# Later loads of x and the residual, an earlier weight piece and a later root in a gated attention and FFN kernel

## The chip, the cores and the metric

The kernel runs on one core of a Trainium2 chip. The metric is the device time of one execution in microseconds. The core has a matrix engine (TensorE, PE in the views), a vector engine (VectorE, DVE), a scalar engine (ScalarE, ACT), GpSimd (POOL) and SyncE (SP), which only issues transfers. Each works through its own instruction stream and waits on semaphores for the others. Transfers run on 16 DMA engines; here SP issues most of them and POOL issues those of the integer weights, which are converted to float16 on the way.

## What is computed

The reference, cut to what matters (B = 4, S = 512, H = 512, D = 128, FF = 1792):

```python
xn = (x - mean(x)) / sqrt(var(x) + 1e-5)                  # over the last axis
q, k, v = split(xn @ Wqkv + bqkv, 3)                      # each B x S x 128
attn = softmax(q @ k.T / sqrt(128)) @ v @ Wo + bo
gate = xn @ (gate_t * gate_s[:, None]).T                  # weights in {-1, 0, 1}
up = xn @ (up_t * up_s[:, None]).T
y = (silu(gate) * up) @ (down_t * down_s[:, None]).T
out = x + attn * silu(y)
```

## The kernel before

**Tiling.** Each of the four batches is 512 rows, held as four tiles of 128. The FFN's 1792 columns are cut into 14 chunks (FC) of 128 (`gate_chunk(b, c)`), the weights gate_w and up_w into 7 pieces (WP) of 256 columns, so piece k holds chunks 2k and 2k + 1. To keep float32 accuracy, activations are split into a high and a low float16 part, and each product of the two runs as several float16 matmuls.

**Batch 0.** The program of every engine is written out by hand. TensorE's order in batch 0 is: transposes of xn and chunks 0 and 1, then chunks 2 and 3, `project_qk(0)`, chunk 4, `scores(0)`, chunks 5 to 7, `project_v(0)`, chunks 8 and 9, `probs_times_v(0)`, chunk 10, `project_o(0)`, chunk 11, the next batch's q and k, chunk 12, its v, chunk 13, and the down projection. Later batches have a like order. Ahead of an even chunk of batch 0 TensorE waits for the piece (`gu_loaded`, L1063).

**A chunk on the other engines.** ACT takes the tanh of the gate (L455), DVE makes gate_act (L731) and hidden (L737), ACT takes the high part (L460), POOL the low part hid_lo (L351). Between the chunks stands the softmax of the batch: row maxima (L692) on DVE, exponentials on ACT, `invert_sum` and `scale_probs` on DVE (L701, L705), `take_probs_hi` on ACT (L433), `take_probs_lo` on DVE (L713), transposes by SP (L274, L276). `probs_times_v` waits for these and for qkv_lo (L341, POOL), its first matmul is L1030. `evacuate_o` on ACT and `split_o` on DVE (L719 oT_hi, L721 oT_lo) follow, and `project_o` reads oT_hi in L1047 and L1048 and oT_lo in L1050.

**The next batch's layernorm.** x of batch b lies in half b % 2 of x_both. `layernorm_stats` (L588) reads it, `layernorm_variance` does four aggregates (L594), var_eps (L605) and a first guess of the inverse root (L608), `layernorm_newton` three Newton steps in ten small instructions (L616 to L625) of 128 x 4 elements. Its result is used by `layernorm_apply(1, ...)`, which stands behind take_probs_lo(0, 3).

**Queues.** SP issues in this order: x of batch 0; wqkv and wo, when the first two chunks' weights are there; x of batch 1 behind piece 1; two rows (bo, down_s); x of batch 2; then per batch the residual (`load_x_out`), the transposes of probs (`turn_probs`) and of the next xn (`turn_xn`), and the stores. POOL issues the weights of chunks 0 and 1, piece 1, and then one piece behind each of its first hid_lo operations: piece c + 2 behind hid_lo of chunk c.

Of the kernel before, what the change touches and what calls it, by code (L numbers as in the profile page):

```python
# [24 lines left out]
def gated_attention_ffn(nc, x, wqkv, bqkv, wo, bo, gate_t, up_t, down_t, gate_s, up_s, down_s, out):  # L25
# [16 lines left out]
    WP = FF // PF  # L42
# [7 lines left out]
    with ExitStack() as ctx:  # L50
# [194 lines left out]
        @block.sync  # L245
        def _(sp):
            def load_x(b):
                for t in range(TT):

                    if b == 2 and t == 0:  # L250
                        sp.wait_ge(xt_full, 2)
                    elif b > 2:
                        sp.wait_ge(xrows_lo_made, (b - 3) * TT + (t + 1))
                    sp.dma_start(x_sb(b)[:, t, :], x_tiles[b, t]).then_inc(x_loaded[b % 2][t], 16)

            def turn_xn(b):

                if b >= 2:
                    sp.wait_ge(up_full, (b - 1) * FC)
                for t in range(TT):  # L260
                    cols = bass.ts(t, P)
                    sp.wait_ge(xrows_hi_made, (b - 1) * TT + (t + 1))
                    sp.dma_start_transpose(xn_hi[:, b % 2, :, cols], xn_rows_hi[:, t, :]).then_inc(xhi_turned[t], 16)
                    sp.wait_ge(xrows_lo_made, (b - 1) * TT + (t + 1))
                    sp.dma_start_transpose(xn_lo[:, b % 2, :, cols], xn_rows_lo[:, t, :]).then_inc(xlo_turned[t], 16)

            def turn_probs(b):

                if b >= 1:
                    sp.wait_ge(out_made, b * PC)  # L270
                for t in range(TT):
                    cols = bass.ts(t, P)
                    sp.wait_ge(probs_hi_made, b * TT + (t + 1))
                    sp.dma_start_transpose(pt_hi[:, :, cols], probs_hi[:, t, :]).then_inc(phi_turned[t], 16)  # L274
                    sp.wait_ge(probs_lo_made, b * TT + (t + 1))
                    sp.dma_start_transpose(pt_lo[:, :, cols], probs_lo[:, t, :]).then_inc(plo_turned[t], 16)  # L276

            def load_x_out(b):
                for t in range(TT):
                    if b >= 1:  # L280
                        sp.wait_ge(out_stored[t], b * STORES[t])
                    sp.dma_start(x_out[:, t, :], x_tiles[b, t]).then_inc(xout_loaded[t], 16)

            def store_group(b):
                for n, (t, lo, hi) in enumerate(PIECES):
                    sp.wait_ge(out_made, b * PC + (n + 1))
                    sp.dma_start(out_tiles[b, t][:, lo:hi], x_out[:, t, lo:hi]).then_inc(out_stored[t], 16)

            load_x(0)

            sp.wait_ge(first_gate_loaded[1], 16)
            sp.wait_ge(first_up_loaded[1], 16)
            for n in range(2):
                sp.dma_start(wqkv_sb[:, bass.ts(n, HC // 2)], wqkv_rows[:, bass.ts(n, HC // 2)]).then_inc(
                    wqkv_loaded[n], 16)
            sp.dma_start(wo_sb[:], wo).then_inc(wo_loaded, 16)
            sp.wait_ge(gu_loaded[1], 32)
            load_x(1)
            sp.dma_start(bo_row[:], bo.to_broadcast([P, H])).then_inc(rows_loaded, 16)
            sp.dma_start(half_down_s[:], down_s.to_broadcast([P, H])).then_inc(rows_loaded, 16)  # L300
            load_x(2)
            for b in range(B):
                load_x_out(b)
                turn_probs(b)
                if b + 1 < B:
                    turn_xn(b + 1)
                if b == 1:
                    load_x(3)
                store_group(b)
            for t in range(TT):  # L310
                sp.wait_ge(out_stored[t], B * STORES[t])

        @block.gpsimd
        def _(pool):
            nc.gpsimd.memset(identity[:], 0.0).then_inc(identity_made, 1)
            nc.gpsimd.memset(ones[:], 1.0).then_inc(ones_made, 1)
            pool.wait_ge(identity_made, 1)
            nc.gpsimd.affine_select(out=identity[:], in_=identity[:], compare_op=ALU.not_equal, fill=1.0,
                                    base=0, pattern=[[-1, P]], channel_multiplier=1).then_inc(identity_made, 1)


            def load_gate_up(k):
                for w, rows in ((gate_w, gate_rows), (up_w, up_rows)):
                    pool.dma_start(w[:, :, bass.ts(k, PF)], rows[:, :, bass.ts(k, PF)]).then_inc(gu_loaded[k], 16)

            def load_down(q):
                pool.dma_start(down_w[:, :, bass.ts(q, H // B)],
                               down_t[q].rearrange("p (c h) -> p c h", c=FC)).then_inc(down_loaded, 16)

            def take_rows_lo(b, tiles=range(TT)):  # L330
                for t in tiles:
                    pool.wait_ge(xrows_hi_made, (b - 1) * TT + (t + 1))
                    if b >= 2:
                        pool.wait_ge(xlo_turned[t], (b - 1) * 16)
                    nc.gpsimd.tensor_tensor(xn_rows_lo[:, t, :], x_sb(b)[:, t, :], xn_rows_hi[:, t, :],
                                            ALU.subtract).then_inc(xrows_lo_made, 1)

            def take_qkv_lo(b, names):
                for n in names:
                    pool.wait_ge(qkv_hi_made, b * 3 + (n + 1))  # L340
                    nc.gpsimd.tensor_tensor(qkv_lo[:, n, :], qkv_f32[:, n, :], qkv_hi[:, n, :],  # L341
                                            ALU.subtract).then_inc(qkv_lo_made, 1)

            def add_bo(b):
                for t in range(HT):
                    pool.wait_ge(attn_read, b * HT + (t + 1))
                    nc.gpsimd.tensor_tensor(attn[:, t, :], attn[:, t, :], bo_row[:], ALU.add).then_inc(attn_made, 1)

            def take_hidden_lo(b, c):
                pool.wait_ge(hi_made, b * FC + (c + 1))  # L350
                nc.gpsimd.tensor_tensor(hid_lo[:, c, :], hidden[:, c % 2, :], hid_hi[:, c, :],  # L351
                                        ALU.subtract).then_inc(lo_made, 1)

            pool.wait_ge(x_loaded[0][1], 16)
            for c in range(2):
                cols = bass.ts(c, P)
                pool.dma_start(gate_w[:, :, cols], gate_rows[:, :, cols]).then_inc(first_gate_loaded[c], 16)  # L357
                pool.dma_start(up_w[:, :, cols], up_rows[:, :, cols]).then_inc(first_up_loaded[c], 16)
            load_gate_up(1)
            for b in range(B):  # L360
                for c in range(FC):
                    take_hidden_lo(b, c)
                    if b == 0 and c == 3:
                        take_qkv_lo(0, range(0, 2))
                    if b == 0 and c + 2 < WP:
                        load_gate_up(c + 2)
                    if b == 0 and c == 6:
                        take_rows_lo(1, range(0, HT))
                    if b == 0 and c == 7:
                        take_qkv_lo(0, range(2, 3))  # L370
                        take_rows_lo(1, range(HT, TT))
                    if b == 0 and 7 <= c < 7 + B:
                        load_down(c - 7)
                    if c == (10 if b == 0 else 6):
                        if b == 0:
                            pool.wait_ge(rows_loaded, 32)
                        add_bo(b)
                    if c == (11 if b == 0 else 7) and b + 1 < B:
                        take_qkv_lo(b + 1, range(0, 2))
                    if c == (12 if b == 0 else 8) and b + 1 < B:  # L380
                        take_qkv_lo(b + 1, range(2, 3))
                if b + 2 < B:
                    take_rows_lo(b + 2)
# [200 lines left out]
        def _(dve):  # L584
# [13 lines left out]
            def layernorm_newton(b):  # L598
                for k in range(9):
                    rsqrt_step(ln_step, (b - 1) * LN_STEPS + 4 + k, k, slice(0, TT))  # L600
# [243 lines left out]
            take_qkv_hi(0, 0)  # L844
            take_qkv_hi(0, 1)
            layernorm_stats(1)
            layernorm_variance(1)
            layernorm_newton(1)
            gate_chunk(0, 4)
            dve.wait_ge(norm_step, NORM_STEPS + 2)  # L850
            row_maximum(0, 0)
# [7 lines left out]
            invert_sum(0, 0)  # L859
            scale_probs(0, 0)  # L860
            gate_chunk(0, 5)
            take_probs_lo(0, 0)
            invert_sum(0, 1)
            scale_probs(0, 1)
# [352 lines left out]
```

## Time and profile before

| | |
|---|---|
| median of 3 runs | 373.12 us (372.99 to 374.02) |
| profiled execution | 372.34 us |
| its span | 370.5 us |
| TensorE busy | 364.1 us, 98% |
| DVE, ACT, POOL busy | 216.4, 138.1, 121.2 us |

The span is what the trace covers; the execution's time has 1.8 us more. Views show times from the span's start. An engine's time is busy, or idle with the event that ended the idle time. Matmuls are pipelined: the end that the trace gives to one lies behind the start of the next, so distances on TensorE are best taken from start to start.

### The profile page before, as it was taken

To read this page: it belongs to the slowest core of one execution; us is meant where nothing else is said; L and a number is where in the kernel's file an instruction comes from. 1 tells how busy PE (TensorE), PEld (TensorE's weight loads), DVE (VectorE), ACT (ScalarE), POOL (GpSimd) and SP (SyncE) were. 2 spreads that over 40 slices of the span, in tenths; PEclk is the share of its full clock that TensorE was granted. 3 is DMA by queue.
4 is the path that set the end of the run, shared out by engine and by line. 5 is a ranking of instruction groups with operands and counts; after the bars stand their busy time and mean duration, and the time that the engine had idled before them with its cause. 6 is when DMAs were issued, how large, how long until landed. Compare 5 with 4: busy or idle time off the path is not lost.

```text
span 370.5 us, 5457 instructions
## 1 busy us (share of the span) xinstructions
PE 364.1 (98%) x2108; PEld 191.0 (52%) x2108; DVE 216.4 (58%) x455; ACT 138.1 (37%) x241; POOL 121.2 (33%) x115
## 2 busy tenths in 40 slices
PE   8998999999999999999999999999999999999996
PEld 8843464464474444644456444464447444444445
DVE  6678877667566654377657655334256665443336
ACT  2563755324116443333212744333211654334101
POOL 6058449728001235332600234333200123433100
PEclk9999999999999999999999999999999999999999
DMA  8999967920114443000003443000001440000011
GB/s 158 256 301 203 122 100 107 181 27 1 39 67 137 99 99 129 0 3 0 28 30 127 103 100 70 2 1 2 0 30 71 141 97 5 2 0 1 2 57 57
DMA packets 55641, 27.37 MB, mean 74 GB/s; under 512 B 41408, under 2 KB 49600, under 8 KB 55616
## 3 DMA queue, kind: packets, MB, share of 16 engines
q1 hardware_dynamic: 39504, 21.51, 21.7%
q0 software_dynamic: 15680, 5.51, 13.1%
q8 instruction: 16, 0.26, 0.3%
q10 hardware_dynamic: 432, 0.02, 0.1%
q14 instruction: 9, 0.07, 0.1%
HBM read 20.99 MB, written 4.19 MB: 68 GB/s over the span
## 4 chain that ended last, share of the span: by engine, by line
PE 90%; DMA 6%; POOL 1%; ACT 1%; DVE 0%; issue 0%; SPq 0%; DVEq 0%
PE psum L947 54%; PE psum L1092 26%; DMA up_w<-in_up_t 4%; PE psum L964 3%; DMA wqkv_sb<-in_wqkv 2%; PE psum L969 1%; PE psum L1048 1%; PE psum L1047 1%; PE psum L1036 1%; PE psum L1031 1%; PE psum L1030 1%; PE psum L1050 1%; DMA x_both<-in_x 1%; POOL gate_w L357 0%; POOL hid_lo L351 0%; ACT probs L478 0%
## 5 line engine op out<-in xcount | busy, mean ns | idle before, releaser
L351 POOL TENSOR_TENSOR hid_lo<-hidden,hid_hi 128x512 f16<-128x512 f32 x56 | 65.5, 1169 | 206.5 <-ACT hid_hi L460 206.3
L1092 PE MATMUL psum<-down_w,hid_hi 128*128 128x512 f16 (+2 forms) x336 | 88.8, 308 | 0.0
L1092 PE MATMUL psum<-down_w,hid_lo 128*128 128x512 f16 (+2 forms) x336 | 88.4, 308 | 0.0
L947 PE MATMUL psum<-xn_hi,gate_w 128*128 128x512 f16 x216 | 81.9, 379 | 1.7 <-DMA up_w<-in_up_t 1.7
L947 PE MATMUL psum<-xn_lo,gate_w 128*128 128x512 f16 x216 | 81.9, 379 | 0.0
L947 PE MATMUL psum<-xn_lo,up_w 128*128 128x512 f16 x216 | 81.9, 379 | 0.0
L947 PE MATMUL psum<-xn_hi,up_w 128*128 128x512 f16 x216 | 81.9, 379 | 0.0
L460 ACT ACTIVATE hid_hi<-hidden 128x512 f16<-128x512 f32 x56 | 35.2, 628 | 92.0 <-DVE hidden L737 92.0
L731 DVE SCALAR_TENSOR_TENSOR gate_act<-gate_act,psum 128x512 f32<-128x512 f32 x56 | 38.4, 685 | 51.3 <-ACT gate_act L455 51.1
L737 DVE SCALAR_TENSOR_TENSOR hidden<-gate_act,hid_scale,psum 128x512 f32<-128x512 f32 x56 | 41.9, 748 | 10.7 <-PE psum L947 9.5
L455 ACT ACTIVATE gate_act<-psum,tanh_scale 128x512 f32<-128x512 f32 x56 | 38.0, 679 | 24.6 <-PE psum L947 24.6
L1092 PEld LDWEIGHTS psum<-down_w,hid_hi 128*128 128x128 f16 x336 | 32.9, 98 | 20.9
L1092 PEld LDWEIGHTS psum<-down_w,hid_lo 128*128 128x128 f16 x336 | 32.9, 98 | 20.9
L465 ACT ACTIVATE probs<-probs 128x512 f32<-128x512 f32 (+2 forms) x24 | 11.7, 488 | 75.2 <-DVE probs L746 75.2
L947 PEld LDWEIGHTS psum<-xn_hi,gate_w 128*128 128x128 f16 x216 | 21.1, 98 | 27.2 <-DMA up_w<-in_up_t 2.2
L746 DVE TENSOR_TENSOR probs<-psum,half_down_s 128x512 f32<-128x512 f32 (+2 forms) x24 | 12.3, 512 | 37.9 <-PE psum L1092 37.4
L947 PEld LDWEIGHTS psum<-xn_hi,up_w 128*128 128x128 f16 x216 | 21.2, 98 | 25.4
L947 PEld LDWEIGHTS psum<-xn_lo,up_w 128*128 128x128 f16 x216 | 21.1, 98 | 25.4
L947 PEld LDWEIGHTS psum<-xn_lo,gate_w 128*128 128x128 f16 x216 | 21.1, 98 | 24.1
L688 DVE CAST qkv_hi<-wqkv_sb 128x512 f16<-128x512 f32 x12 | 9.0, 758 | 22.3 <-ACT wqkv_sb L401 13.6
L341 POOL TENSOR_TENSOR qkv_lo<-wqkv_sb,qkv_hi 128x512 f16<-128x512 f32 x12 | 14.3, 1198 | 12.6 <-DVE qkv_hi L688 12.6
L713 DVE SCALAR_TENSOR_TENSOR probs_lo<-probs,probs_scale,probs_hi 128x512 f16<-128x512 f32 x16 | 12.3, 771 | 7.1 <-DVE probs_scale L705 4.1
(136 smaller groups left out, 404.6 us busy)
## 6 DMA issues: line engine op xcount, KB each, us to landing
x_both<-in_x SPq DMA_DIRECT2D x16, 256.0 KB, 4.2
x_out<-in_x SPq DMA_DIRECT2D x16, 256.0 KB, 4.1
out<-x_out SPq DMA_DIRECT2D x12, 256.0 KB, 2.0
down_w<-in_down_t POOLq DMA_DIRECT2D x4, 448.0 KB, 8.4
gate_w<-in_gate_t POOLq DMA_DIRECT2D x6, 256.0 KB, 6.0
up_w<-in_up_t POOLq DMA_DIRECT2D x6, 256.0 KB, 7.5
wqkv_sb<-in_wqkv SPq DMA_DIRECT2D x2, 384.0 KB, 5.0
out<-x_out SPq DMA_DIRECT2D x4, 128.0 KB, 1.7
```

The lines of the kernel that those rows point to most:

```text
L341: nc.gpsimd.tensor_tensor(qkv_lo[:, n, :], qkv_f32[:, n, :], qkv_hi[:, n, :], ALU.subtract).then_inc(qkv_lo_made, 1)
L351: nc.gpsimd.tensor_tensor(hid_lo[:, c, :], hidden[:, c % 2, :], hid_hi[:, c, :], ALU.subtract).then_inc(lo_made, 1)
L455: nc.scalar.activation(gate_act[:, c % 2, :], gate_bank(c), ACT.Tanh, scale=tanh_scale[:, c:c + 1]).then_inc(gtanh_made, 1)
L460: nc.scalar.activation(hid_hi[:, c, :], hidden[:, c % 2, :], ACT.Copy).then_inc(hi_made, 1)
L465: nc.scalar.activation(y_tanh[:, n % 2, lo:hi], half_y[:, n % 2, lo:hi], ACT.Tanh).then_inc(ytanh_made, 1)
L713: nc.vector.scalar_tensor_tensor(out=probs_lo[:, t, :], in0=probs[:, t, :], scalar=probs_scale[:, t:t + 1], in1=probs_hi[:, t, :], op0=ALU ...
L731: nc.vector.scalar_tensor_tensor(out=gate_act[:, c % 2, :], in0=gate_act[:, c % 2, :], scalar=1.0, in1=gate_bank(c), op0=ALU.add, op1=ALU. ...
L737: nc.vector.scalar_tensor_tensor(out=hidden[:, c % 2, :], in0=gate_act[:, c % 2, :], scalar=hid_scale[:, c:c + 1], in1=up_bank(c), op0=ALU ...
L746: nc.vector.tensor_tensor(half_y[:, n % 2, lo:hi], down_bank(n, lo, hi), half_down_s[:, lo:hi], ALU.mult).then_inc(halfy_made, 1)
L947: last = nc.tensor.matmul(out, stationary, moving, start=(n == 0), stop=(n == len(terms) - 1))
L964: nc.tensor.matmul(bank, w[:, j, cols], xn_hi[:, b % 2, j, :], start=(j == 0 and w is wqkv_hi), stop=False)
L1092: last = nc.tensor.matmul(down_bank(n, lo, hi), half[:, c, bass.ts(t, P)], down_w[:, c, lo:hi], start=(c == 0 and half is hid_hi), stop=(c ...
```

## The change

Four edits, in the streams of three engines:

- SP waits for piece 3 of the weights (`gu_loaded[3]`) before it issues x of batch 2, and with it everything behind in its queue, the residual of batch 0 first.
- POOL issues piece 2 not behind hid_lo of chunk 0 but ahead of it, once wo has landed.
- Pieces 3 to 6 move one chunk forward in POOL's stream: piece c + 3 stands behind hid_lo of chunk c.
- DVE computes variance and root for batch 1 behind chunk 5 instead of ahead of chunk 4. The statistics stay.

```diff
@@ -298,6 +298,8 @@
             load_x(1)
             sp.dma_start(bo_row[:], bo.to_broadcast([P, H])).then_inc(rows_loaded, 16)
             sp.dma_start(half_down_s[:], down_s.to_broadcast([P, H])).then_inc(rows_loaded, 16)
+
+            sp.wait_ge(gu_loaded[3], 32)
             load_x(2)
             for b in range(B):
                 load_x_out(b)
@@ -357,13 +359,15 @@
             load_gate_up(1)
+            pool.wait_ge(wo_loaded, 16)
+            load_gate_up(2)
             for b in range(B):
                 for c in range(FC):
                     take_hidden_lo(b, c)
                     if b == 0 and c == 3:
                         take_qkv_lo(0, range(0, 2))
-                    if b == 0 and c + 2 < WP:
-                        load_gate_up(c + 2)
+                    if b == 0 and c + 3 < WP:
+                        load_gate_up(c + 3)
@@ -844,8 +848,6 @@
             layernorm_stats(1)
-            layernorm_variance(1)
-            layernorm_newton(1)
             gate_chunk(0, 4)
@@ -859,6 +861,8 @@
             gate_chunk(0, 5)
+            layernorm_variance(1)
+            layernorm_newton(1)
             take_probs_lo(0, 0)
```

Line numbers of the changed kernel are higher by 2 inside the stream of POOL and by 4 behind it.

DVE in batch 0, before: from the statistics of batch 1 to the row maxima, the root between the statistics and chunk 4.

```order
L588 BN_STATS stats<-x_both 128x6 x4
L594 BN_AGGR mean_var<-stats 128x2 x4
L605 TENSOR_SCALAR var_eps<-mean_var 128x4
L608 TENSOR_SCALAR rs_y<-var_eps 128x4
L617 TENSOR_TENSOR rs_t<-rs_y 128x4
L620 SCALAR_TENSOR_TENSOR rs_u<-rs_t,var_eps 128x4
...
L625 SCALAR_TENSOR_TENSOR rstd<-rs_u,rs_scaled 128x4
L731 SCALAR_TENSOR_TENSOR gate_act<-gate_act,psum 128x512
L737 SCALAR_TENSOR_TENSOR hidden<-gate_act,hid_scale,psum 128x512
L692 TENSOR_REDUCE row_max<-psum 128x1
```

The same engine now, from chunk 5 on; ahead of it the statistics are followed at once by chunk 4.

```order
L735 SCALAR_TENSOR_TENSOR gate_act<-gate_act,psum 128x512
L741 SCALAR_TENSOR_TENSOR hidden<-gate_act,hid_scale,psum 128x512
L598 BN_AGGR mean_var<-stats 128x2 x4
L609 TENSOR_SCALAR var_eps<-mean_var 128x4
L612 TENSOR_SCALAR rs_y<-var_eps 128x4
L621 TENSOR_TENSOR rs_t<-rs_y 128x4
L624 SCALAR_TENSOR_TENSOR rs_u<-rs_t,var_eps 128x4
...
L629 SCALAR_TENSOR_TENSOR rstd<-rs_u,rs_scaled 128x4
L717 SCALAR_TENSOR_TENSOR probs_lo<-probs,probs_scale,probs_hi 128x512
```

The 16 small instructions moved from between statistics and chunk 4 to between chunk 5 and take_probs_lo(0, 0).

POOL now, from piece 1 to the second hid_lo; before, the first L353 (then L351) stood right behind piece 1, and the pair behind the wait was piece 2's, issued behind it.

```order
L326 DMA gate_w<-in_gate_t 128x4x256
L326 DMA up_w<-in_up_t 128x4x256
L326 DMA gate_w<-in_gate_t 128x4x256 [waits wo_loaded]
L326 DMA up_w<-in_up_t 128x4x256
L353 TENSOR_TENSOR hid_lo<-hidden,hid_hi 128x512 [waits hi_made]
L326 DMA gate_w<-in_gate_t 128x4x256
L326 DMA up_w<-in_up_t 128x4x256
L353 TENSOR_TENSOR hid_lo<-hidden,hid_hi 128x512 [waits hi_made]
```

Piece 2 moved ahead of the first hid_lo, and the pair behind that one is now piece 3.

## Rows read from the trace of the kernel before

**Rows 1.** Page: busy us (share) x instructions; granted TensorE clock in 40 slices.

```profile
PE 364.1 (98%) x2108; PEld 191.0 (52%) x2108; DVE 216.4 (58%) x455; ACT 138.1 (37%) x241; POOL 121.2 (33%) x115
...
PEclk9999999999999999999999999999999999999999
```

**Rows 2.** Waits of TensorE: who waited for whom, us in total, times, longest.

```profile
PE psum L947 <- DMA up_w<-in_up_t: 1.7, 1, 1.7
```

**Rows 3.** Timeline of TensorE, batch 0: start, us, instruction, [idle before <-releaser].

```profile
29.14 1.89 PE L969 MATMUL psum<-xn_lo,wqkv_hi 128*128 128x512 f16 x8
32.71 0.39 PE L947 MATMUL psum<-xn_hi,gate_w 128*128 128x512 f16 x1 [1.68 <-DMA up_w<-in_up_t]
...
42.00 0.38 PE L947 MATMUL psum<-xn_lo,up_w 128*128 128x512 f16 x1
...
58.71 0.38 PE L1030 MATMUL psum<-pt_sb,qkv_hi 128*128 128x512 f16 x1
...
65.19 0.38 PE L1050 MATMUL psum<-wo_hi,oT_lo 128*128 128x512 f16 x1
```

**Rows 4.** Tiles up_w, then wo_sb: time from issue to landing.

```profile
DMA to landing us min/median/max: 4.2/5.9/10.9
...
DMA to landing us min/median/max: 5.8/5.8/5.8
```

**Rows 5.** Timeline of SP's queue, batch 0.

```profile
12.30 0.47 SPq L296 DMA_DIRECT2D wo_sb<-in_wo  x1
...
20.39 3.18 SPq L282 DMA_DIRECT2D x_out<-in_x  x4
43.11 1.30 SPq L274 DMA_TRANSPOSE pt_sb<-probs_hi  x1
```

**Rows 6.** Timeline of POOL, batch 0, and the last row of batch 1.

```profile
19.85 1.16 POOL L351 TENSOR_TENSOR hid_lo<-hidden,hid_hi 128x512 f16<-128x512 f32 x1 [10.85 <-ACT hid_hi L460]
...
21.73 0.75 POOL L324 DMA_DIRECT2D up_w<-in_up_t  x1
...
44.45 1.15 POOL L351 TENSOR_TENSOR hid_lo<-hidden,hid_hi 128x512 f16<-128x512 f32 x1 [2.40 <-ACT hid_hi L460]
...
55.68 1.39 POOL L341 TENSOR_TENSOR qkv_lo<-wqkv_sb,qkv_hi 128x512 f16<-128x512 f32 x1 [0.36 <-DVE qkv_hi L688]
...
168.69 1.16 POOL L351 TENSOR_TENSOR hid_lo<-hidden,hid_hi 128x512 f16<-128x512 f32 x1 [2.00 <-ACT hid_hi L460]
```

**Rows 7.** Timeline of DVE, batch 0, and the last two rows of batch 1.

```profile
34.67 0.38 DVE L594 BATCH_NORM_AGGREGATE mean_var<-stats 128x2 f32<-128x6 f32 x4
...
35.49 0.16 DVE L617 TENSOR_TENSOR rs_t<-rs_y 128x4 f32<-128x4 f32 x1
...
37.22 0.68 DVE L731 SCALAR_TENSOR_TENSOR gate_act<-gate_act,psum 128x512 f32<-128x512 f32 x1
...
42.96 0.75 DVE L737 SCALAR_TENSOR_TENSOR hidden<-gate_act,hid_scale,psum 128x512 f32<-128x512 f32 x1
43.62 0.74 DVE L713 SCALAR_TENSOR_TENSOR probs_lo<-probs,probs_scale,probs_hi 128x512 f16<-128x512 f32 x1
...
63.33 0.69 DVE L721 TENSOR_TENSOR oT_lo<-wo_sb,oT_hi 128x512 f16<-128x512 f32 x1
...
167.20 0.75 DVE L737 SCALAR_TENSOR_TENSOR hidden<-gate_act,hid_scale,psum 128x512 f32<-128x512 f32 x1 [0.38 <-PE psum L947]
...
168.85 1.02 DVE L625 SCALAR_TENSOR_TENSOR rs_y<-rs_u,rs_y 128x4 f32<-128x4 f32 x1
```

**Rows 8.** Waits between 42 and 65 us: all of DVE, one of ACT.

```profile
DVE gate_act L731 <- ACT gate_act L455: 2.8, 3, 1.3
DVE probs_lo L713 <- ACT probs_hi L433: 1.3, 2, 0.9
DVE qkv_hi L688 <- ACT wqkv_sb L411: 1.2, 1, 1.2
...
ACT probs_hi L433 <- DVE probs_scale L705: 0.8, 2, 0.5
```

## The prediction

> **What bounds the kernel now.** I read the busy table first, then the waits by engine, then the timelines of the first 70 us. The reader should see in [rows 1] that TensorE is busy for 364.1 of 370.5 us, and always at 2.4 GHz (the clock row shows full speed in every slice). So the span is TensorE's work plus the few places where it stands still. [rows 2] shows the only one inside the program that has a DMA behind it: before L947 it waits 1.7 us for a piece of up_w. The other idle time is at the start and behind the last matmul, and the change touches neither. [rows 3] gives the place: chunk 4 of batch 0, whose first matmul starts at 32.71. A matmul with 512 columns starts every 0.216 us, so the eight of L969 that began at 29.14 let the next one start at 29.14 + 8 x 0.216 = 30.87. The stall is therefore worth 32.71 - 30.87 = 1.84 us, start to start, a little more than the 1.7 us of the wait view (the view lets the last matmul run to its modelled end). That is the ceiling of the gain: 0.49% of 373.12. The profiled execution took 372.34 us, its span 370.5 and 1.8 us around it; the median of the runs is 0.78 us above it. I make the sum on the trace and carry the difference over to the median.
>
> **Piece 2 of the weights (chunks 4 and 5) is issued earlier.** It has to be in place at 30.87. The wo load is issued at 12.30 and lands 5.8 us later [rows 4, 5], at 18.1. POOL has nothing to do before its first hid_lo at 19.85 [rows 6], so it can issue both halves there, 0.75 us each as at 21.73, the second at about 18.9. A half of up_w landed 4.2 us after its issue at best, 5.9 in the middle and 10.9 at worst, the last being this very piece with x of batch 2 and the residual queued around it [rows 4]. That bounds the landing between 18.9 + 4.2 = 23.1 and 18.9 + 10.9 = 29.8. Both ends are before 30.87, so I take the stall of chunk 4 as gone. POOL is free again at about 19.7, just before its hid_lo at 19.85: cost nothing, and a few tenths there hit nobody, since that operation frees a buffer that DVE wants back only with chunk 2. Pieces 3 to 6 keep the places in POOL's queue that pieces 2 to 5 had, each one chunk earlier than its own, so none is later than before.
>
> **x of batch 2 and the residual wait for piece 3.** Piece 3 is issued behind the first hid_lo, its second half at about 21.7. With the bounds above it lands between 25.9 and 32.6. Behind the wait SP has eight issues queued; the last four took 3.18 us [rows 5], so eight are done in at most 6.4 us, at 39 at the latest. Behind them stands the first transpose of probs, issued at 43.11 before. It is ready perhaps 2.5 us earlier now, at 40.6. So the added wait costs SP nothing. x of batch 2 is read first by the statistics behind project_o of batch 0, whose first L1050 starts at 65.19 [rows 3], and the residual later still. Issued at 39 and landed 10 us later, both would be there. Cost zero.
>
> **The roots move: the part that decides.** Before, DVE ran the aggregates and the root of batch 1 from 34.67 to 37.22 and only then took chunk 4 [rows 7]: 2.55 us. Now chunk 4 can be taken at 34.67, when its tanh is there (chunk 4's gate is full at about 30.87 + 8 x 0.216 = 32.6), the row maxima come 2.5 us earlier, and the 2.55 us stand behind chunk 5. Up to that point the total of DVE's work is the same. So take_probs_lo(0, 0), which started at 43.62, would start at the same time, but for two costs.
>
> First, chunk 5's hidden now waits for TensorE. DVE would be ready at 42.96 - 2.55 = 40.41. The last up matmul of the chunk starts at 42.00 - 1.84 = 40.16 and runs 0.38 [rows 3], so hidden starts at about 40.6: 0.2 us lost.
>
> Second, POOL. Its hid_lo of the same chunk starts 168.69 - 167.20 = 1.49 us after hidden starts [rows 6, 7]; before, the pair at 42.96 and 44.45 has the same distance. For chunk 5 it started at 44.45, behind take_probs_lo(0, 0), where nothing was in its way. Now the root stands there: the step of L617, 0.82 us behind the first aggregate and so 1.48 us behind hidden's start, meets it to a hundredth. What such a meeting costs is shown by one row of batch 1: L625 at 168.85, 0.16 us behind the start of a hid_lo of 1.16 us, took 1.02 us instead of the 0.16 to 0.17 that a step of four columns takes elsewhere, and ended with POOL's operation [rows 6, 7]. That is a loss of 0.85. A step that meets it right at its start loses almost all of POOL's 1.16: 1.0. I take 0.95. The Trainium skill ("SBUF — State Buffer", section "Who interferes with whom") says that a VectorE instruction with two inputs in SBUF and a GpSimd instruction that reads SBUF share one port pair, and that whoever issues first keeps it for the whole instruction. By that rule the loss would be the rest of POOL's instruction, about 1.0 here and 0.99 at the row; the row has 0.85, and the sum goes by the rows. The rule speaks against this change, for the root's steps are just such instructions, and take_probs_lo, which stood there before, was over in time.
>
> So the softmax chain of batch 0 is late by 0.2 + 0.95 = 1.15 us from take_probs_lo(0, 0) on. Bounds: 0.2 without the meeting, 1.2 with the longest.
>
> **Who waits for that chain.** From scale_probs(0, 1) to the split of O, DVE and ACT hand work to each other: [rows 8] shows DVE idle for ACT and ACT idle for DVE, and in that stretch DVE never for TensorE. A slip in it stays in it. Its slack against TensorE before: qkv_lo of v ends at 55.68 + 1.39 = 57.07 and L1030 starts at 58.71, slack 1.64; oT_lo ends at 63.33 + 0.69 = 64.02 and the first L1050 starts at 65.19, slack 1.17. TensorE needs some 0.05 us between the event and the start, as at 32.71, so the narrowest slack is 1.12. TensorE now comes 1.84 earlier and the chain 1.15 later. It stalls in L1030 first (57.07 + 1.15 + 0.05 = 58.27 against an arrival at 56.87) and again in project_o. The first L1050 starts at 64.02 + 1.15 + 0.05 = 65.22 instead of 65.19.
>
> **Sum:** the 1.84 us taken away before chunk 4 are paid back by waits in probs_times_v and project_o, and TensorE leaves project_o 0.03 us late. Behind it nothing changes: the next projection waits for transposes issued by SP up to 5 us before their use. Profiled time 372.4, median 373.12 + 0.03, with the slip rounded up for the second meeting of L617 and POOL: **373.2 us**.
>
> **Rivals.**
> Full gain: the chain is not late and TensorE does not catch up with it. It would need 0.7 us less chain than before (1.84 - 1.12), for which I see only shorter waits of ACT. Against it: the rows of the split of O. 373.12 - 1.84 = 371.3. Chance 0.10.
>
> No meeting: POOL's hid_lo of chunk 5 falls between steps or behind the root, because ACT comes to hid_hi later. The slip is 0.2, the gain 1.12 - 0.2 = 0.9: 372.2. For it: hundredths decide the order at the start of POOL's operation. Against it: POOL's operation spans about six steps of 0.2 us, so one of them meets it wherever it starts within the root. Chance 0.15.
>
> Slower: a second instruction of the later chain is caught by a POOL operation, such as a take_probs_lo of batch 0 or a later root step. Price again 0.85 to 1.0: slip 2.1, TensorE leaves project_o 1.0 us late, 374.1. It decides from a slip of 1.12 on; each tenth above is a tenth in the span. Against it: hid_lo of the later chunks shifts with the chain, so old distances stay. Chance 0.10.
>
> The change doesn't do what it says: piece 2 still lands after 30.87, because the wo load or the piece is slower. As the chain binds anyway, the time stays near 373.1. Chance 0.05.
>
> Forecast: chance 0.60.
>
> **How the numbers follow.** A measurement of this kernel tells about 0.3% from no change, that is 1.12 us: 372.0 to 374.2. The forecast and the failed prefetch lie within. The full gain lies below; of the case without a meeting, centred on 372.2, a third falls below 372.0: 0.10 + 0.05 = 0.15 for faster. Of the slower rival, centred on 374.1, about half lies above 374.2, with a little for what I haven't seen: 0.07. The rest, 0.78, is no change. The range from 372.0 to 374.2 leaves out the full gain and the outer parts of two rivals.
>
> **What the profile of the changed kernel would show.** Right: no idle time before chunk 4, chunk 4's first matmul at 30.9; hidden of chunk 5 at 40.6; one step of the root at 42 of about 1 us; take_probs_lo(0, 0) at 44.8; idle time of TensorE before L1034 (the old L1030) of about 1.4 us and smaller stalls in project_o; its last stationary oT_lo at the time of before. Wrong: a stall that stays before chunk 4, no long step in the root, or TensorE going from 32 to 85 without idle time, which would make the time 371.3. An idle time of TensorE after project_o, or the transposes of probs queued behind the late loads, would mean that SP's queue was mispriced.

## The result, and the profile after

The changed kernel takes 374.19 us in the median of 21 runs (372.98 to 375.72), the kernel before 373.12 in as many (371.36 to 374.8). The ratio is 1.0033, with a 95% interval of 1.0019 to 1.0047: 0.7 to 1.75 us slower. The forecast was 373.2, no change. The upper end of its range, 374.2, lies 0.01 us above the median, but a loss was measured where none was forecast: the interval leaves out no change.

Page and waits of TensorE, the changed kernel (they answer to [rows 1] and [rows 2]; line numbers are higher by 4, inside POOL's stream by 2):

```profile
PE 365.6 (98%) x2108; PEld 191.7 (51%) x2108; DVE 217.9 (58%) x455; ACT 137.9 (37%) x241; POOL 121.1 (32%) x115
...
PE psum L951 <- DVE gate_act L735: 1.2, 1, 1.2
...
PE psum L1034 <- POOL qkv_lo L343: 1.1, 1, 1.1
PE psum L951 <- ACT probs L430: 0.5, 1, 0.5
```

The DMA's line is gone and three others took its place. One belongs to the start (before chunk 2, on DVE, because wqkv landed late: ACT could first read it at 17.91 us, in the profile of before at 15.75); two belong to the softmax chain of batch 0: `project_v` waits for the fourth exponential, `probs_times_v` for qkv_lo.

Timeline of TensorE, the changed kernel (answers to [rows 3]; the first row is the first matmuls of `project_qk(0)`):

```profile
27.84 1.03 PE L968 MATMUL psum<-xn_hi,wqkv_hi 128*128 128x512 f16 x4
...
33.02 0.38 PE L951 MATMUL psum<-xn_hi,gate_w 128*128 128x512 f16 x1
...
60.91 0.39 PE L1034 MATMUL psum<-pt_sb,qkv_hi 128*128 128x512 f16 x1 [1.08 <-POOL qkv_lo L343]
...
67.86 0.39 PE L1054 MATMUL psum<-wo_hi,oT_lo 128*128 128x512 f16 x1
```

Chunk 4 starts without idle time, 5.18 us behind `project_qk(0)`. TensorE then loses it in `project_v`, `probs_times_v` and `project_o`. Its first oT_lo matmul starts 67.86 - 27.84 = 40.02 us behind the start of `project_qk(0)`; in the profile of before it was 65.19 - 25.68 = 39.51 (25.68 is where the same row stands in the timeline of before). I use this distance below, because the start-up ahead of it differs from one execution to the next.

Timeline of DVE, the changed kernel (answers to [rows 7]):

```profile
33.16 2.16 DVE L692 CAST qkv_hi<-wqkv_sb 128x512 f16<-128x512 f32 x2 [1.53 <-ACT wqkv_sb L405]
35.24 2.46 DVE L592 BATCH_NORM_STATS2 stats<-x_both 128x6 f32<-128x512 f32 x4
...
43.34 0.75 DVE L741 SCALAR_TENSOR_TENSOR hidden<-gate_act,hid_scale,psum 128x512 f32<-128x512 f32 x1
...
44.82 0.16 DVE L621 TENSOR_TENSOR rs_t<-rs_y 128x4 f32<-128x4 f32 x1
45.02 1.01 DVE L624 SCALAR_TENSOR_TENSOR rs_u<-rs_t,var_eps 128x4 f32<-128x4 f32 x1
...
47.40 0.75 DVE L717 SCALAR_TENSOR_TENSOR probs_lo<-probs,probs_scale,probs_hi 128x512 f16<-128x512 f32 x1
```

And of POOL beside it:

```profile
33.88 1.15 POOL L343 TENSOR_TENSOR qkv_lo<-wqkv_sb,qkv_hi 128x512 f16<-128x512 f32 x1 [0.36 <-DVE qkv_hi L692]
...
44.83 1.18 POOL L353 TENSOR_TENSOR hid_lo<-hidden,hid_hi 128x512 f16<-128x512 f32 x1 [3.87 <-ACT hid_hi L464]
```

The forecast meeting is there: hid_lo starts 44.83 - 43.34 = 1.49 us behind hidden. The step of L621 that the forecast had in its way (then L617) starts 0.01 us ahead of it and takes its usual 0.16; the next one, L624, is the one that meets it and takes 1.01 us, 0.85 more than its usual 0.16. But there is a second meeting that the forecast didn't have: two casts of qkv_hi take 2.16 us. In the profile of before they took 1.25:

```profile
31.01 1.25 DVE L688 CAST qkv_hi<-wqkv_sb 128x512 f16<-128x512 f32 x2 [1.27 <-ACT wqkv_sb L401]
...
32.00 2.38 POOL L341 TENSOR_TENSOR qkv_lo<-wqkv_sb,qkv_hi 128x512 f16<-128x512 f32 x2 [0.36 <-DVE qkv_hi L688]
```

The row puts both casts together; one by one, the second started at 33.94 in the changed kernel, 0.06 behind the start of POOL's qkv_lo, and took 1.38 us, and in the profile of before at 31.84, 0.16 ahead of it, and took 0.41.

### The profile page after: what moved, and what is told of

Same layout as the page of the kernel before. It is cut to its first block, busy times and chain, and to the rows that moved or that the text cites. A ratio compares the mean times of both kernels' runs of the same rounds, so it can differ in the third digit from the quotient of the medians.

```text
span 373.2 us, 5458 instructions
## 1 busy us (share of the span) xinstructions
PE 365.6 (98%) x2108; PEld 191.7 (51%) x2108; DVE 217.9 (58%) x455; ACT 137.9 (37%) x241; POOL 121.1 (32%) x115
## 4 chain that ended last, share of the span: by engine, by line
PE 87%; DVE 5%; DMA 4%; ACT 1%; POOL 1%; issue 1%; SPq 0%; DVEq 0%
PE psum L951 50%; PE psum L1096 26%; PE psum L968 4%; PE psum L973 2%; DMA wqkv_sb<-in_wqkv 2%; DMA up_w<-in_up_t 1%; PE psum L1054 1%; PE psum L1034 1%; PE psum L1051 1%; PE psum L1052 1%; PE psum L1040 1%; PE psum L1035 1%; DVE gate_act L735 1%; DMA x_both<-in_x 1%; DVE row_max L696 1%
## 5 line engine op out<-in xcount | busy, mean ns | idle before, releaser
L353 POOL TENSOR_TENSOR hid_lo<-hidden,hid_hi 128x512 f16<-128x512 f32 x56 | 65.4, 1168 | 198.2 <-ACT hid_hi L464 198.0
L735 DVE SCALAR_TENSOR_TENSOR gate_act<-gate_act,psum 128x512 f32<-128x512 f32 x56 | 38.4, 685 | 52.3 <-ACT gate_act L459 52.2
L1096 PEld LDWEIGHTS psum<-down_w,hid_lo 128*128 128x128 f16 x336 | 32.9, 98 | 20.9
L692 DVE CAST qkv_hi<-wqkv_sb 128x512 f16<-128x512 f32 x12 | 9.8, 816 | 22.7 <-ACT wqkv_sb L405 13.9
```

Source lines behind the costliest of these rows:

```text
L735: nc.vector.scalar_tensor_tensor(out=gate_act[:, c % 2, :], in0=gate_act[:, c % 2, :], scalar=1.0, in1=gate_bank(c), op0=ALU.add, op1=ALU. ...
L1096: last = nc.tensor.matmul(down_bank(n, lo, hi), half[:, c, bass.ts(t, P)], down_w[:, c, lo:hi], start=(c == 0 and half is hid_hi), stop=(c ...
```

## The experiments

Theories at stake: the root behind chunk 5 lengthens a chain without slack (A); the moved transfers cost time (B). Two more ask where the whole microsecond comes from: the stall in the first profile of before was unusually long (A1), or it is always there and the second meeting makes the difference (A2). Each time below is the median beside that of the kernel before in the same session, which was 373.1 to 373.4.

**The loads alone.** The root back at its old place, loads as changed:

```diff
             layernorm_stats(1)
+            layernorm_variance(1)
+            layernorm_newton(1)
             gate_chunk(0, 4)
...
             gate_chunk(0, 5)
-            layernorm_variance(1)
-            layernorm_newton(1)
             take_probs_lo(0, 0)
```

> The changed kernel with the root of batch 1 back at its old place, ahead of chunk 4; the loads as changed. Theory A (the root behind chunk 5 lengthens the DVE and ACT chain of batch 0's softmax, which has no slack left; the loads do what they should): the stall of up to 1.84 us before chunk 4 goes, the chain keeps its old place, TensorE gains up to the chain's slack of 1.12 us: 0.2 to 1.1 us faster than before, 1.2 to 2.2 faster than the changed kernel. Theory B (the later or earlier transfers cost time, the root is innocent): as slow as the changed kernel, about 1 us slower than before.

373.51 us against 373.28, ratio 1.0009 (0.9988 to 1.003). With all transfers moved the kernel is not measurably slower than before, but the interval goes up to 1.003; it takes the next experiment, where the loss comes without any moved transfer, and the early statistics further down, where the same transfers go with a gain, to put B out. A's gain isn't there either. Timeline and waits of TensorE:

```profile
26.79 1.03 PE L968 MATMUL psum<-xn_hi,wqkv_hi 128*128 128x512 f16 x4
...
65.19 0.39 PE L1054 MATMUL psum<-wo_hi,oT_lo 128*128 128x512 f16 x1
...
PE psum L968 <- DMA xn_hi<-xn_rows_hi: 0.6, 1, 0.6
```

The distance is 38.40, that is 1.11 us less than 39.51: the slack of 1.12 us, to a hundredth (in this profile the casts took 1.25). But 0.6 of it is lost again before `project_qk(1)`, to a transpose of xn.

**The root alone.** The kernel before with only the root moved:

```diff
             layernorm_stats(1)
-            layernorm_variance(1)
-            layernorm_newton(1)
             gate_chunk(0, 4)
...
             gate_chunk(0, 5)
+            layernorm_variance(1)
+            layernorm_newton(1)
             take_probs_lo(0, 0)
```

> The kernel before with only the root moved behind chunk 5; all transfers as before. Theory A: DVE idles for TensorE in chunks 4 and 5, hidden of chunk 5 starts at about 42.5, the root of 2.55 us and the meeting with POOL of 0.85 to 1.0 follow: take_probs_lo(0, 0) at 46.6 instead of 43.6, slip 3.0, less the slack of 1.12: 1.9 us slower than before (375.0). Theory B: same as before.

374.49 us against 373.28, ratio 1.0039 (1.0018 to 1.006): the whole loss, with no transfer moved. In its profile the distance is 66.47 - 26.08 = 40.39, 0.88 us more than in the first profile of before. The stall before chunk 4 was 0.7 us by the wait view instead of 1.7, and hidden of chunk 5 started 15.86 us behind `project_qk(0)`, where the expectation had 42.5 - 25.68 = 16.8. That fits a loss of 1.2 us (medians) to 1.5 (ratio) instead of 1.9: DVE idled less for TensorE than I had reckoned.

**No meeting at the root.** POOL's hid_lo of chunk 5 waits until the root is over:

```diff
                 for c in range(FC):
+                    if b == 0 and c == 5:
+                        pool.wait_ge(probs_lo_made, 1)
                     take_hidden_lo(b, c)
```

> The changed kernel, but POOL's hid_lo of chunk 5 waits for take_probs_lo(0, 0), so that it can't run beside the root; POOL has time there. Theory A: no step of the root is longer than 0.2 us, the chain and the time are 0.85 to 1.0 us shorter than the changed kernel's: about as before. If the meeting is not what costs (theory B, or a chain that isn't binding): same as the changed kernel.

373.02 us against 373.28, ratio 0.9991 (0.9972 to 1.001), against 1.0033 (1.0019 to 1.0047) for the changed kernel. Its DVE timeline and TensorE's first oT_lo matmul:

```profile
40.99 0.75 DVE L743 SCALAR_TENSOR_TENSOR hidden<-gate_act,hid_scale,psum 128x512 f32<-128x512 f32 x1 [0.38 <-PE psum L953]
...
42.48 0.16 DVE L623 TENSOR_TENSOR rs_t<-rs_y 128x4 f32<-128x4 f32 x1
42.67 0.16 DVE L626 SCALAR_TENSOR_TENSOR rs_u<-rs_t,var_eps 128x4 f32<-128x4 f32 x1
...
44.21 0.75 DVE L719 SCALAR_TENSOR_TENSOR probs_lo<-probs,probs_scale,probs_hi 128x512 f16<-128x512 f32 x1
...
64.67 0.39 PE L1056 MATMUL psum<-wo_hi,oT_lo 128*128 128x512 f16 x1
```

No step is long, and `project_qk(0)` starts at 26.06 here, so take_probs_lo is 18.15 behind it; before it was 43.62 - 25.68 = 17.94. The difference of 0.21 us is the forecast's first cost, the wait for TensorE at hidden, alone. The casts happened to miss POOL in this profile (1.21 us). So the rival without a meeting was rightly priced at 0.2 us of slip, and its gain of 0.9 us is there in the distance, 64.67 - 26.06 = 38.61 instead of 39.51. In the time it is not: 373.02 against 373.28. Taking the meeting away took the loss away, which shows that the meeting decided; that little more came of it fits that most executions meet POOL at the casts, as the next profiles suggest.

**Both kernels profiled again.** No edit:

> The kernel before, unchanged, profiled again. Theory A1 (the 1.84 us of the first profile was an unusually long stall): the stall before chunk 4 is shorter here, 0 to 1 us from start to start, the distance from the first matmul of project_qk(0) to the first L1050 is about 38.6 to 39.0 us instead of 39.51, and the start-up before project_qk(0) differs by up to 2 us between profiles. Theory A2 (the stall is always there and the whole extra microsecond of the changed kernel comes from a second meeting with POOL): stall of 1.7 to 1.9 us again, distance 39.5.

> The kernel before, unchanged, once more. As for the first copy: theory A1 a stall of 0 to 1 us and a distance of 38.6 to 39.0 us, theory A2 1.7 to 1.9 us and 39.5.

> The changed kernel, unchanged, profiled again. Both theories: no stall before chunk 4, one root step of about 1.0 us. Two casts of qkv_hi take 1.25 us together if they miss POOL and 2.17 if one of them meets it; the distance from project_qk(0) to the first oT_lo matmul is 39.5 us in the first case and 40.0 or more in the second. If that meeting is a matter of hundredths, it comes in some profiles only.

| profile | first matmul of project_qk(0) | two casts | chunk 4 starts | distance to oT_lo | distance to the end of the span |
|---|---|---|---|---|---|
| before, first | 25.68 | 1.25 | 32.71 | 39.51 | 344.8 |
| before, second | 25.89 | 2.16 | 32.91 | 39.50 | 345.1 |
| before, third | 27.98 | 2.18 | 33.16 | 39.32 | 345.0 |
| changed, first | 27.84 | 2.16 | 33.02 | 40.02 | 345.4 |
| changed, second | 26.61 | 2.17 | 31.79 | 40.03 | 345.4 |

The last column is the span of the profile less the start of `project_qk(0)`.

Neither A1 nor A2 holds as stated. The stall of 1.7 us came back in the second profile of before and was absent in the third:

```profile
20.50 0.38 PE L947 MATMUL psum<-xn_hi,gate_w 128*128 128x512 f16 x1 [1.75 <-DVE gate_act L731]
```

This is the third profile of before: TensorE lost 1.75 us earlier, at the start, and piece 2 was then there in time. Piece 2 lands at 32.1 to 33.0 in the four profiles with the transfers of before (32.1 in the root alone), and that swallows part of a late start. And the casts meet POOL in both further profiles of before. In the second it costs nothing, for the stall still covers it, but it uses up the slack:

```profile
64.45 0.69 DVE L721 TENSOR_TENSOR oT_lo<-wo_sb,oT_hi 128x512 f16<-128x512 f32 x1
65.39 0.38 PE L1050 MATMUL psum<-wo_hi,oT_lo 128*128 128x512 f16 x1
```

Less the 0.05 us between an event and the start, 65.39 - (64.45 + 0.69) leaves 0.20 us where the first profile had 1.12. In the third there is no stall, and the late chain alone keeps the distance at 39.32; the loads alone, with neither stall nor meeting, had 38.40. So before the change the stall and the late chain lie over each other and only the longer one counts, and in the changed kernel the root's meeting comes on top.

Whether the casts meet POOL is decided by more than hundredths. Apart from the two kernels below in which POOL is held back there, they take 2.16 to 2.18 us in nine of twelve profiles and 1.21 to 1.25 in three (the first of before, the loads alone, no meeting at the root). In the nine, hidden of chunk 3 starts 3.04 to 3.05 us behind `project_qk(0)`, in the three 3.24 to 3.31. Its hid_lo on POOL is then later too, and the first cast, which meets it, lasts until about 0.3 us behind its end in both cases. POOL's qkv_lo waits for that cast: it starts 0.04 to 0.06 us ahead of the second cast in the nine, and 0.15 to 0.16 behind it in the three. What sets the place of that hidden is open.

**Casts before qkv_lo.** The changed kernel, with POOL held back at the casts:

```diff
                     if b == 0 and c == 3:
+                        pool.wait_ge(qkv_hi_made, 2)
                         take_qkv_lo(0, range(0, 2))
```

> The changed kernel, but POOL starts the first qkv_lo only when both casts of qkv_hi are done. Theory A (two meetings of DVE with POOL lengthen the chain, 0.9 us at the casts and 0.85 at the root): the casts take 1.25 us in the profile, the distance from project_qk(0) to oT_lo is 38.4 us instead of 39.28, and the time is 0.6 to 0.9 us under the changed kernel's, about that of before. If the casts' meeting is hidden: same as the changed kernel.

373.62 us against 373.23, ratio 1.0003 (0.9986 to 1.0021). Timeline of DVE:

```profile
31.81 1.21 DVE L693 CAST qkv_hi<-wqkv_sb 128x512 f16<-128x512 f32 x2 [1.53 <-ACT wqkv_sb L406]
32.93 2.47 DVE L593 BATCH_NORM_STATS2 stats<-x_both 128x6 f32<-128x512 f32 x4
```

The distance is 65.93 - 26.49 = 39.44, 0.59 us less than in the changed kernel with the meeting. DVE's oT_lo starts 38.69 behind the start instead of 39.27 or 39.28, where I had expected 38.4: hidden of chunk 5 waits 0.38 us for TensorE again once DVE is early. In the trace the second meeting is part of the loss; the intervals of the two times just touch (up to 1.0021 here, from 1.0019 there).

**No wait on SP.** The changed kernel without its first edit:

```diff
-            sp.wait_ge(gu_loaded[3], 32)
             load_x(2)
```

> The changed kernel without SP's wait for piece 3, so x of batch 2 and the residual are issued at once as before. By the prediction's bound piece 2 lands at 29.8 at the latest and chunk 4 doesn't stall, so the wait is worth nothing: same time as the changed kernel (the chain binds anyway), chunk 4's first matmul 5.18 us behind project_qk(0)'s first. Rival: piece 2 still queues behind those loads and chunk 4 starts later than that.

373.96 us against 373.23, ratio 1.0023 (0.9998 to 1.0048), not told from the changed kernel. But the rival is right about chunk 4. Landing of piece 2's half of up_w and timeline of TensorE:

```profile
DMA to landing us min/median/max: 12.8/12.9/13.0
...
32.23 0.39 PE L950 MATMUL psum<-xn_hi,gate_w 128*128 128x512 f16 x1 [0.72 <-DMA up_w<-in_up_t]
```

The row groups the halves issued between 18.5 and 24 us. Issued at 19.35, piece 2 still lands at 32.2, as late as before; with the wait it took 7.0 us. My bound of 10.9 was no bound: the earlier the piece is issued, the longer it stands beside the two megabytes of x and residual. The root alone has piece 2 issued at 21.86 and landed at 32.13, so 2.5 us of earlier issue gained nothing. The earlier issue doesn't take the stall away without the wait on SP; whether the wait would do it without the earlier issue was not run.

**Early statistics.** Loads as changed, root at its old place, and two statistics moved into DVE's idle time before the casts (`layernorm_stats` is given the tiles as its second argument; that part of the diff is left out):

```diff
             gate_chunk(0, 3)
+            layernorm_stats(1, range(0, HT))
             take_qkv_hi(0, 0)
             take_qkv_hi(0, 1)
-            layernorm_stats(1)
+            layernorm_stats(1, range(HT, TT))
+            layernorm_variance(1)
+            layernorm_newton(1)
             gate_chunk(0, 4)
...
             gate_chunk(0, 5)
-            layernorm_variance(1)
-            layernorm_newton(1)
             take_probs_lo(0, 0)
```

> The loads as changed, the root at its old place, and two of the four statistics of batch 1 moved into the 1.27 us in which DVE is idle for ACT before take_qkv_hi(0, 0). Theory A: the chain is 1.2 us shorter than before, its slack grows to 2.3 us, more than the 1.84 us of the stall, so the stall's whole worth is gained: 1.5 to 1.8 us faster than before (371.4). Theory B: as slow as the changed kernel.

372.13 us against 373.28, ratio 0.9968 (0.9954 to 0.9982): the same transfers as in the changed kernel, and faster than before. The distance is 65.05 - 26.80 = 38.25 although the casts met POOL. The next limit shows in the waits of TensorE, where the transposes of xn end a wait before `project_qk(1)`:

```profile
PE psum L970 <- DMA xn_hi<-xn_rows_hi: 0.7, 1, 0.7
```

**down_w earlier.** The same, with the down_w loads behind hid_lo of chunks 4 and 5:

```diff
-                    if b == 0 and 7 <= c < 7 + B:
-                        load_down(c - 7)
+                    if b == 0 and c in (4, 5):
+                        load_down(2 * (c - 4))
+                        load_down(2 * (c - 4) + 1)
```

> The kernel with early statistics, the root at its old place, and the four down_w loads issued behind hid_lo of chunks 4 and 5 instead of 7 to 10, so that they don't run beside the transposes of xn. Theory: the stall of 0.6 to 0.7 us that appeared before project_qk(1) came from transposes that landed up to 8 us after their issue beside those loads; it goes, the transposes land in 2.4 to 4 us, and the kernel is 0.6 us faster than with early statistics alone: about 1.6 to 1.8 us under before. Rival: the transposes are late because SP issues them late; then the stall stays.

377.71 us against 373.39, ratio 1.0107 (1.0067 to 1.0146). A clear miss: TensorE no longer waits for the transposes of xn, but the loads got in the way of those of probs. Waits of TensorE and landing of the transposes of probs issued between 43 and 57 us:

```profile
PE psum L1037 <- DMA pt_sb<-probs_hi: 5.2, 1, 5.2
...
DMA to landing us min/median/max: 7.4/8.7/9.3
```

In the kernel before the same transposes landed in 2.5 us in the median, 4.1 at most.

**down_w later.** Early statistics, with the down_w loads one chunk later:

```diff
-                    if b == 0 and 7 <= c < 7 + B:
-                        load_down(c - 7)
+                    if b == 0 and 8 <= c < 8 + B:
+                        load_down(c - 8)
```

> The kernel with early statistics and the root at its old place, with the four down_w loads one chunk later (behind hid_lo of chunks 8 to 11). If the stall before project_qk(1) comes from transposes of xn that land late beside these loads, the last xn_hi transpose lands sooner (under 7 us instead of 8), the stall of 0.7 us shrinks or goes, and the time is up to 0.7 us under that of early statistics alone; down_w has to be there by about 84 and should be by 80. If the transposes are late for another reason, the stall stays.

371.69 us against 373.23, ratio 0.995 (0.993 to 0.9969). Landing of the last xn_hi transpose (issued between 62 and 64.5 us) in this kernel:

```profile
DMA to landing us min/median/max: 5.3/5.3/5.3
```

With early statistics alone it was 8.1. TensorE's waits have no DMA left. The time can't be told from that of early statistics alone (its interval, 0.9954 to 0.9982, overlaps). The two experiments together show that transposes are late where these loads stand beside them.

**All three.** Early statistics, later down_w, casts before qkv_lo (the last three diffs but down_w earlier):

> Early statistics, root at its old place, down_w one chunk later, and qkv_lo behind both casts. Theory A: the chain is 2 us shorter than in the typical profile of before, TensorE never waits for it, only start-up and its own work are left: distance from project_qk(0) to the first oT_lo matmul 37.7 us (39.3 to 39.5 in the kernel before), 1.5 to 2.0 us faster than before (371.4 to 371.8), the best of all.

371.66 us against 373.23, ratio 0.994 (0.9919 to 0.9961), the fastest, beside 371.69 without the wait at the casts: those two can't be told apart. Timeline and waits of TensorE:

```profile
26.86 1.03 PE L971 MATMUL psum<-xn_hi,wqkv_hi 128*128 128x512 f16 x4
...
64.59 0.39 PE L1057 MATMUL psum<-wo_hi,oT_lo 128*128 128x512 f16 x1
...
PE psum L1123 <- POOL ones L318: 1.1, 1, 1.1
```

The distance is 37.73, and TensorE's work alone would be 39.51 - 1.84 = 37.67. One line of waits is left, that of the first microsecond, so in TensorE's order as it stands little more is to be had but from the start-up. One meeting is left too, where nothing waits for it: the root's var_eps step (L611) takes 0.73 us beside POOL's qkv_lo instead of 0.17.

## Why the prediction was wrong, point by point

- **The stall of chunk 4 goes: right.** Its first matmul comes 5.18 us behind `project_qk(0)` in both profiles. The reason given was half wrong: the earlier issue with its bound of 29.8 was not enough, SP's wait was needed (landing 12.9 us without, 7.0 with it).
- **Its worth of 1.84 us: too high for a typical execution.** The first profile of before has the earliest start of all fourteen. Piece 2 lets chunk 4 start at 32.2 to 32.9, so what the stall costs is what is left of the start's variation: 1.84 us at a start of 25.68, 0.91 at 26.08 (the root alone), nothing at 27.98. I argued from a single execution.
- **The root meets POOL and loses 0.85 to 1.0 us: right.** The step took 1.01 us, a loss of 0.85 where the sum had 0.95, at the forecast distance of 1.49 us behind hidden. Kept away from POOL, the slip was 0.21 us, as forecast.
- **The step that failed** is "Up to that point the total of DVE's work is the same. So take_probs_lo(0, 0), which started at 43.62, would start at the same time, but for two costs." The total is the same, but the chain's place is not: the second cast of qkv_hi meets POOL's qkv_lo in most executions (2.16 to 2.18 us for the pair instead of 1.25), in both kernels. The first profile of before had missed it, by 0.16 us, so I saw neither the meeting nor that it uses up the slack. In the terms of the sum, the narrowest slack of 1.12 us is the one that was wrong: in the second profile of before it is 0.20. With the slack gone, most of the root's meeting reaches TensorE. Against the first profile the chain slips by 39.27 - 37.65 = 1.62 us instead of 1.15, from the start of `project_qk(0)` to that of oT_lo on DVE; against the other two it slips by 0.7. TensorE's distance grew by 0.5 to 0.7 us instead of 0.03.
- **The rival for slower: near in number, partly by luck.** It had a second meeting, with a chance of 0.10, but in an instruction behind the root and in the changed kernel alone; the one found is ahead of the root and in both kernels. It forecast a slip of 2.1 us and TensorE 1.0 us late; the profiles show 1.62 and 0.5. The measured 374.19 is its 374.1, but not by its sum.
- **Sum on the measured time: half of it stays open.** Up to oT_lo the changed kernel's distance is 0.5 to 0.7 us longer. But the second and third profile of before lose some 0.3 us behind it, where TensorE waits 0.2 us by the wait view for a transpose of xn, and to the end of the span the changed kernel is only 0.2 to 0.6 us longer. The medians differ by 1.07 us, with an interval of 0.7 to 1.75. Among the kernels with the change the two measures do agree: to the end of the span, no meeting at the root gives 370.2 - 26.06 = 344.1, 1.2 less than the changed kernel (its median is 1.17 less), and the casts before qkv_lo give 371.3 - 26.49 = 344.8, 0.6 less (0.57 less). What is missing against the kernel before would have to lie ahead of `project_qk(0)`. There the profiles differ most in TensorE's opening block of 44 matmuls, which ends long before the first moved transfer; here that of the first profile of before and that of all three together:

```profile
1.14 6.68 PE L1116 MATMUL psum<-ones 128*128 128x128 f32 x44 [1.14 <-POOL ones L316]
...
1.14 8.06 PE L1123 MATMUL psum<-ones 128*128 128x128 f32 x44 [1.14 <-POOL ones L318]
```

  Two starts are 0.213 us apart at first and 0.112 from some point on, which comes after 12 to 27 of them. The block takes 6.54 to 7.38 us in the five profiles of kernels without SP's wait and 7.27 to 8.06 in the nine with it. None of the edits touches it; whether that is chance or comes with the changed program, no run here tells.
- **"The next projection waits for transposes issued by SP up to 5 us before their use": wrong as a reason.** The time of issue was read, not that of landing. The last xn_hi transpose landed 7.4 us after its issue at 62.52, at 69.9, against a use at 70.80. It didn't decide in the changed kernel, since TensorE came no earlier, but with the full gain TensorE would have been there at 70.80 - 1.84 = 68.96, about 1 us too early, half of that gain; the loads alone ran into it, and the second and third profile of before did by 0.2 us.
- **SP's added wait costs its queue nothing: right.** SP was idle before each transpose of probs that was bound by DVE.

## What to carry to other kernels

A stall that one profile shows may hide something: ask which chain had been using that slack, and take two or three profiles of the kernel before you price it. When work is moved between engines that hold each other up, look at every pair of their operations that start within two tenths of a microsecond of each other, on the way to the moved work too: which of the two comes first can differ from one execution to the next, and with it the slack. And read when a transfer lands, not when it is issued: piece 2 issued 2.4 us earlier (19.35 instead of 21.73) still landed at 32.2 instead of 32.7, until the loads beside it were held back.

## What the runs showed of the hardware

- A POOL operation under way held up DVE until its end: a step of 128 x 4 elements that takes 0.16 us took 1.01 when POOL's hid_lo had started 0.2 us ahead of it, and a cast of 128 x 512 that takes 0.41 to 0.43 took 1.38 when qkv_lo had started 0.05 ahead. With the POOL operation held back, either was gone.
- The Trainium skill ("SBUF — State Buffer", section "Who interferes with whom") says that a VectorE instruction with two inputs in SBUF contends with a GpSimd instruction that reads SBUF, that casts can contend too when they run in a mode with two ports, and that whoever issues first keeps the ports for the whole instruction. The trace agrees for the root's step: L624 at 45.02 ended at 46.03, POOL's operation at 46.01. It lasted for the 0.99 us that were left of POOL's operation and 0.02 more, so what it lost over its usual 0.16 was 0.85 and not the whole rest.
- Transposes by DMA were slow beside the converting down_w loads: 8.7 us in the median instead of 2.5. A wait of 5.2 us on TensorE followed, and the granted clock fell, for the only time amid one of these profiles:

```profile
PEclk9999997899999999999999999999999999999999
```

This is the page's clock row of the kernel with down_w earlier. TensorE stood idle from 57.9 to 63.2 us. The mean granted clock was 0.71 over 60 to 63 us and 0.64 over 63 to 70, that is, part of each at the level of 1.2 GHz instead of 2.4, and 1.00 again from 70 to 77. The slow part went beyond the idle time: the matmuls of `probs_times_v` started every 0.43 us instead of 0.216.
